# Selective scan on eight cores: states kept under GpSimd's shifted products and copied four pairs at once by ScalarE, B for VectorE's direct products taken from PSUM

### Which function is being tuned?

```python
xs = jnp.concatenate([x_hwwh, jnp.flip(x_hwwh, axis=-1)], axis=1)
x_dbl = jnp.einsum('bkdl,kcd->bkcl', xs, x_proj_w)
dts, Bs, Cs = jnp.split(x_dbl, [DT_RANK, DT_RANK + D_STATE], axis=2)
dts = jnp.einsum('bkrl,kdr->bkdl', dts, dt_w)
As = -jnp.exp(A_logs).reshape(K, d, D_STATE)
...
delta = jax.nn.softplus(dts + dt_bias[None, :, :, None])
...
def step(h, inp):
    d_t, x_t, B_t, C_t = inp
    dA = jnp.exp(d_t[..., None] * As)
    h = dA * h + (d_t * x_t)[..., None] * B_t[:, :, None, :]
    y = jnp.einsum('bkdn,bkn->bkd', h, C_t)
    return (h, y)
```

### Which lines change?

GpSimd's product with C is written one column to the left of the state it reads, in a buffer one column wider, so the last column of h survives; ScalarE copies it for four pairs at once. To have the last column always at the right end, the reversed directions now read x and write y backwards, and no scan runs backwards. GpSimd no longer waits for the state copy but for the scan itself. GpSimd makes the direct products of pairs 0, 2, 4, 6; VectorE those of 8, 10, 12, 14, with B spread over the partitions by a matmul into `ps_p`, which then holds B until the fourteenth pair. VectorE multiplies softplus(dt) by x instead of GpSimd, from PSUM, and ScalarE copies softplus(dt) to SBUF. The softplus takes three VectorE operations per half instead of four. Eight buffers h instead of seven; rows are projected two pieces ahead instead of three.

```diff
...
-POOL_N = (2, 4, 6, 10, 14)
+POOL_N = (0, 2, 4, 6)
...
-HR = 7
+HR = 8
+SAVED = 4
+ROW_BUFS = 2
...
+LOG_SLACK = 2.0 ** -21
...
-        b_tok = [p.sb(f"b_tok{s}", [P, TILES, NS]) for s in range(3)]
+        rows = [xd[:, s, :] for s in range(ROW_BUFS)]
+        b_tok = [p.sb(f"b_tok{s}", [P, TILES, NS]) for s in range(2)]
...
-        relu = p.sb("relu", [P, 2, CH])
+        relu = p.sb("relu", [P, CH])
         delta = p.sb("delta", [P, 2, CH])
...
-        b_rep = p.sb("b_rep", [P, 2, CH])
-        h = [p.sb(f"h{s}", [P, 2, CH]) for s in range(HR)]
-        state = p.sb("state", [P, 2, PAIRS])
+        b_rep = p.sb("b_rep", [P, CH])
+        states = p.sb("h", [P, HR, 2, 1 + CH])
+        h = [states[:, s, :, 1:1 + CH] for s in range(HR)]
+        hc = [states[:, s, :, 0:CH] for s in range(HR)]
+        state = p.sb("state", [P, PAIRS, 2])
...
             k, c = divmod(t, CB)
-            c = c if k < 2 else CB - 1 - c
-            part = slice(c * ROWS, (c + 1) * ROWS)
+            part, along = slice(c * ROWS, (c + 1) * ROWS), slice(None)
+            if k >= 2:
+                first = N // WW - 1 - c * ROWS
+                part, along = slice(first, first - ROWS if first >= ROWS else None, -1), slice(None, None, -1)
...
             x = t * PAIRS + n
             if x >= HR:
                 eng.wait_ge(y_summed, 2 * (x - HR) + 2)
+                eng.wait_ge(state_saved, (x - HR) // SAVED + 1)
             eng.wait_ge(u_loaded[q], 16 * QN * (t + 1))
-            eng.wait_ge(b_loaded[hf], 16 * (t + 1))
-            return eng.tensor_tensor(h[x % HR][:, :, :], u_rep[:, q], halves(b_rep[:, hf, :], 2), ALU.mult)
+            if n in POOL_N:
+                eng.wait_ge(b_loaded, 16 * (t + 1))
+                weight = b_rep[:, :]
+            else:
+                eng.wait_ge(b_spread, t + 1)
+                weight = ps_p[:, :]
+            return eng.tensor_tensor(h[x % HR], u_rep[:, q], halves(weight, 2), ALU.mult)
...
@@ -670,16 +681,28 @@
                     pe.wait_ge(rows_ready, t + 1)
                     if t or half:
                         pe.wait_ge(delta_ready, 2 * t + half)
-                    pe.matmul(ps_p[:, :], dtw[:, t // CB, half * P:(half + 1) * P], rows[t % 2][2 * NS:XD, :],
+                        pe.wait_ge(u_ready, 2 * t + half)
+                    if t >= 2 and half == 0:
+                        pe.wait_ge(dbx_ready, dve_before(t - 1, 0))
+                    pe.matmul(ps_p[:, :], dtw[:, t // CB, half * P:(half + 1) * P], rows[t % ROW_BUFS][2 * NS:XD, :],
                               start=True, stop=True).then_inc(dt_ready, 1)
 
+                def spread_b(t):
+
+                    last = 2 * min(t + 2, T)
+                    pe.wait_ge(u_ready, last)
+                    pe.wait_ge(delta_ready, last)
+                    pe.wait_ge(spread_ready, 1)
+                    pe.matmul(ps_p[:, :], spread,
+                              rows[t % ROW_BUFS][0:2 * NS, :], start=True, stop=True).then_inc(b_spread, 1)
+
                 def turn_u(t, part):
 
-                    pe.wait_ge(u_ready, t + 1)
+                    pe.wait_ge(u_ready, 2 * t + 2)
                     if part:
                         pe.wait_ge(u_tok_ready, 2 * t + 1)
...
                 def prepare(n, t):
                     if n == 3 and t + 1 < T:
                         expand_dt(t + 1, 1)
-                    if n == 8 and t + 2 < T:
+                    if n == 7:
+                        spread_b(t)
+                    if n == 15 and t + 2 < T:
                         expand_dt(t + 2, 0)
                     if n in (9, 11) and t + 1 < T:
                         turn_u(t + 1, (9, 11).index(n))
-                    if n == 13 and t + 3 < T:
-                        project(t + 3)
-                    if n == 15 and t + 3 < T:
-                        turn_b(t + 3)
+                    if n == 12 and t + 2 < T:
+                        project(t + 2)
+                    if n == 14 and t + 2 < T:
+                        turn_b(t + 2)
...
@@ -727,7 +752,7 @@
                     hf, q = place_of(n)
                     for f in range(2):
                         part = (q + QUADS // 2 * f) % QUADS
-                        pe.matmul(ps_y[part * DB:(part + 1) * DB, f, :], cm("sum4"), h[x % HR][:, f, :],
+                        pe.matmul(ps_y[part * DB:(part + 1) * DB, f, :], cm("sum4"), hc[x % HR][:, f, :],
                                   start=False, stop=(n >= PAIRS - KINDS * QUADS + KINDS * q + 1)).then_inc(y_summed, 1)
...
@@ -779,27 +803,28 @@
                 def copy_rows(t):
 
                     act.wait_ge(xd_ready, t + 1)
+                    if t >= ROW_BUFS:
...
+                        act.wait_ge(dt_ready, 2 * (t - ROW_BUFS + 1))
+                        act.wait_ge(b_spread, t - ROW_BUFS + 1)
+                    act.activation(rows[t % ROW_BUFS], ps_u[0:XD, :], ACT.Copy).then_inc(rows_ready, 1)
+
...
                     act.wait_ge(dt_ready, 2 * t + half + 1)
-                    if t:
-                        act.wait_ge(delta_ready, 2 * t + half - 1)
-                    act.activation(relu[:, half, :], ps_p[:, :], ACT.Relu,
+                    if t or half:
+                        act.wait_ge(sum_ready, 2 * t + half)
+                    act.activation(relu[:, :], ps_p[:, :], ACT.Relu,
                                    bias=dt_bias(t, half)).then_inc(relu_ready, 1)
 
...
+                def copy_delta(t, half):
+
+                    act.wait_ge(u_ready, 2 * t + half + 1)
+                    act.activation(delta[:, half, :], ps_p[:, :], ACT.Copy).then_inc(delta_ready, 1)
+
+                def save(x):
+
+                    n = x % PAIRS
+                    act.wait_ge(scanned, 2 * (x + SAVED))
+                    act.activation(state[:, n:n + SAVED, :], states[:, x % HR:x % HR + SAVED, :, CH],
+                                   ACT.Copy).then_inc(state_saved, 1)
...
                 def prepare(n, t):
-                    if n == 0 and 0 < t < T - 2:
-                        copy_b(t + 2)
-                    if n == 1 and t + 1 < T:
+                    if n == 0 and t + 1 < T:
                         log_dt(t + 1, 0)
                         square_dt(t + 1, 0)
+                    if n == 3 and t + 1 < T:
+                        copy_delta(t + 1, 0)
                     if n == 4 and t + 1 < T:
                         relu_dt(t + 1, 1)
                         abs_dt(t + 1, 1)
+                        exp_dt(t + 1, 1)
                     if n == 5 and t + 1 < T:
-                        exp_dt(t + 1, 1)
                         log_dt(t + 1, 1)
-                    if n == 6 and t + 1 < T:
                         square_dt(t + 1, 1)
-                    if n == 9 and t + 2 < T:
+                    if n == 7 and t + 1 < T:
+                        copy_delta(t + 1, 1)
+                    if n == 13 and t + 2 < T:
+                        copy_rows(t + 2)
+                    if n == 14 and t + 2 < T:
+                        copy_b(t + 2)
+                    if n == 15 and t + 2 < T:
                         relu_dt(t + 2, 0)
                         abs_dt(t + 2, 0)
-                    if n == 11 and t + 2 < T:
                         exp_dt(t + 2, 0)
-                    if n == 14 and t + 3 < T:
-                        copy_rows(t + 3)
...
@@ -918,6 +955,8 @@
                                 act.wait_ge(scanned, v - RING + 1)
                             act.activation(da[v % RING][:, :], d_rep[:, q, f, :], ACT.Exp,
                                            scale=neg_a[:, t // CB, f, n:n + 1]).then_inc(da_ready, 1)
+                        if n % SAVED == 1 and x >= SAVED + 1:
+                            save(x - SAVED - 1)
                         if n == PUT and t:
                             put_y(t - 1)
...
-                def small_or_log(t, half):
+                def near_zero(t, half):
+
+                    v = 2 * t + half
+                    dve.wait_ge(sq_ready, v + 1)
+                    dve.scalar_tensor_tensor(ps_p[:, :], poly[:, half, :], 13.0 / 16.0, ps_p[:, :],
+                                             ALU.add, ALU.mult).then_inc(near_ready, 1)
+
+                def log_or_near(t, half):
 
                     v = 2 * t + half
                     dve.wait_ge(ln_ready, v + 1)
-                    dve.wait_ge(sq_ready, v + 1)
-                    dve.scalar_tensor_tensor(delta[:, half, :], ps_p[:, :], 0.02, delta[:, half, :],
-                                             ALU.is_lt, ALU.add).then_inc(far_ready, 1)
-                    dve.scalar_tensor_tensor(ps_p[:, :], poly[:, half, :], 13.0 / 16.0, ps_p[:, :],
-                                             ALU.add, ALU.mult).then_inc(near_ready, 1)
-
-                def join_delta(t, half):
+                    dve.wait_ge(near_ready, v + 1)
+                    dve.scalar_tensor_tensor(ps_p[:, :], delta[:, half, :], LOG_SLACK, ps_p[:, :],
```

(139 more changed lines are left out.)

20 lines of the change are left out of this document (9 added, 11 removed).

### What does the profiler show before the change?

The page is one execution under the profiler, slowest core; times in us unless marked ns, Lnnn a source line. Parts: engine busy times, 40 slices in busy tenths (PEclk is TensorE's granted clock), DMA queues, the critical chain, the costliest instruction groups (busy, mean ns, idle before and its releaser), DMA issues. The chain is left out here.

```text
span 3741.4 us, 40096 instructions; the slowest of 8 cores (3664.7 to 3741.4 us)
## 1 busy us (share of the span) xinstructions
PE 2768.9 (74%) x12271; PEld 1505.6 (40%) x12271; DVE 2982.6 (80%) x3581; ACT 2414.7 (65%) x3781; POOL 1717.6 (46%) x745
## 2 busy tenths in 40 slices
PE   5667676766666666667666667879999999987776
PEld 2222222222222222222222222538989899873323
DVE  7768989888888888888888866667888787857884
ACT  2266666666666666666666643537777777737994
POOL 3168888888888888888888860000000000000001
PEclk8777878777877777777777777788898898977998
DMA  4053434342525352534343410005576656640000
GB/s 161 32 117 75 114 73 115 70 114 70 117 71 114 75 114 75 113 75 110 79 104 85 100 45 9 1 25 91 90 106 89 98 95 99 95 57 6 1 1 6
DMA packets 160726, 288.46 MB, mean 77 GB/s; under 512 B 23128, under 2 KB 98264, under 8 KB 158688
## 3 DMA queue, kind: packets, MB, share of 16 engines
q1 hardware_dynamic: 160512, 285.90, 36.8%
HBM read 140.58 MB, written 11.01 MB: 41 GB/s over the span
## 5 line engine op out<-in xcount | busy, mean ns | idle before, releaser
L1046 POOL TENSOR_TENSOR h<-h,c_rep 128x1024 f32<-128x1024 f32 x512 | 1207.1, 2358 | 366.6 <-DVE state L976 366.6
L2555 POOL TENSOR_TENSOR gpart<-glate 128x256 f32<-128x256 f32 x8 | 5.8, 724 | 1503.0 <-ACT glate L2510 1502.4
L1008 DVE TENSOR_TENSOR_SCAN h<-ps_da,state,h 128x512 f32<-128x512 f32 x448 | 567.9, 1268 | 138.2 <-issue 103.9
L713 PE MATMUL ps_inflow<-common_sb,ub_tok 128*128 128x128 f32 x2048 | 407.2, 342 | 334.9 <-DVE h L1008 328.8
L1008 DVE TENSOR_TENSOR_SCAN h<-da_sb,state,ps_inflow 128x512 f32<-128x512 f32 x448 | 563.3, 1266 | 80.6 <-ACT ps_da L919 71.7
L730 PE MATMUL ps_y<-h,common_sb 128*32 128x512 f32 x2048 | 588.5, 752 | 47.7 <-POOL h L1046 47.7
L713 PEld LDWEIGHTS ps_inflow<-common_sb,ub_tok 128*128 128x128 f32 x2048 | 279.4, 172 | 675.0 <-DVE h L1008 382.0
L919 ACT ACTIVATE da_sb<-d_rep,neg_a 128x512 f32<-128x512 f32 x512 | 355.4, 716 | 300.2 <-DVE h L1008 298.0
L875 ACT ACTIVATE ub_tok<-u_rows,b_tok 128x256 f32<-128x256 f32 x1024 | 451.5, 495 | 3.6
L1994 ACT ACTIVATE v_hi<-s_ps_v 128x512 fp32r<-128x512 f32 x512 | 305.8, 599 | 186.2 <-PE s_ps_v L1930 177.6
L919 ACT ACTIVATE ps_da<-d_rep,neg_a 128x512 f32<-128x512 f32 x512 | 340.9, 684 | 107.6 <-DVE h L1008 105.4
(11 more groups left out here) (355 smaller groups left out, 4718.6 us busy)
## 6 DMA issues: line engine op xcount, KB each, us to landing
d_rep<-delta SPq DMA_DIRECT2D x512, 128.0 KB, 3.8
xt<-poly SPq DMA_DIRECT2D x512, 128.0 KB, 3.6
phi_in<-phi_table SPq DMA_DIRECT2D x256, 256.0 KB, 5.0
c_rep<-staged_bc SPq DMA_DIRECT2D x128, 256.0 KB
b_rep<-staged_bc SPq DMA_DIRECT2D x64, 256.0 KB
xt<-in_x_cm_dram SPq DMA_DIRECT2D x8, 512.0 KB, 8.2
m_plus<-in_m_plus_dram SPq DMA_DIRECT2D x4, 1024.0 KB, 6.0
m_minus<-in_m_minus_dram SPq DMA_DIRECT2D x4, 1024.0 KB, 9.2
```

Of the source, the lines that this page charges most:

```text
L713: mm = pe.transpose(ps_r[f][:, i * P:(i + 1) * P], ub[hf][:, i, f * QUADS + q, :], identity)
L1008: dve.tensor_tensor_scan(h[x % HR][:, f, order], da[v % RING][:, order], inflow, start, ALU.mult, ALU.add).then_inc(scanned, 1)
L1046: pool.tensor_tensor(h[x % HR][:, :, :], h[x % HR][:, :, :], halves(c_rep[:, g, :], 2), ALU.mult).then_inc(hc_ready, 1)
```

### What were the times without the change?

| | |
|---|---|
| time, median of 3 runs | 3699.75 us |
| profiled execution, slowest core (core 6) | 3741.4 us |
| spans of the 8 cores | 3664.7 to 3741.4 us |
| busy over the span: TensorE, VectorE, ScalarE, GpSimd | 74%, 80%, 65%, 46% |
| 800 to 1200 us (in the scan): TensorE, VectorE, ScalarE, GpSimd | 264.83, 344.03, 273.13, 329.24 us of 400 |
| 1200 to 1600 us: the same | 265.62, 353.74, 272.44, 329.69 us of 400 |
| VectorE's four softplus operations of a half, mean, 1000 to 1600 us | 657, 678, 700, 691 ns |
| VectorE's scans waiting, 300 to 2100 us: for "issue", for ScalarE, for GpSimd | 116.2, 72.5, 36.6 us |

### Did it help?

Faster: a run takes 4.4% less time than it did.

The kernel takes 3531.97 us, the median of 4 runs (3523.26 to 3600.83), against 3694.89 us for the kernel before on the same chips: the ratio is 0.9557, 95% interval 0.953 to 0.9584. It is faster by 4.4%, 163 us, where 300 us were forecast, and the time lies above the forecast range of 3330 to 3490 us. In some runs the cores of one or both dies show a lower granted clock than in the others and the program takes 2 to 3% longer, as in the run of 3600.83 us; ratios and the ranges of the experiments leave such runs out.

A forecast was written before the change was run, and what follows sets the result against it. VectorE was taken to bound a piece: 48.5 us of work, plus waits of some 3 and 1 to 2 us, gives 53 us, 9.4 less than before; 32 times, 300 us off 3700. Predicted 3400 us, range 3330 to 3490.

The forecast's parts named there:

- the sum of the hand-overs: VectorE's waits in a piece: some 3 us near the fifth and sixth pair, another 1 to 2 us for GpSimd's products.
- The prediction's price: State copies leaving VectorE: 16 times 0.2 us a piece net of overlap with scans, and the long copies' 0.9 us besides.
- The sum for VectorE: Work a piece: scans 38.4 us, four products 4.8, six small operations 3.9, two weighings 1.4, together 48.5 us.
- B from PSUM: VectorE's direct products: with B read from PSUM they should stay near 1.2 us, against 2.08 us on average before.
- The fifth and sixth pair: VectorE waits some 3 us there while ScalarE does ReLU, Abs, Exp, Ln and Square between two pairs' exponentials.
- GpSimd's crowd of products: GpSimd's four direct products crowd into seven pairs, costing another 1 to 2 us a piece.
- The way to the other side: ScalarE and TensorE become a ring of waits of 14 us a piece; kernel ends at 3780 us; slower: chance 0.01.

### Why the prediction had the direction right and the size wrong

**The main cause of the miss: the waits.** The forecast was 48.5 us of work and 4.5 us of waits for VectorE in a piece of 16 pairs, 53 us in all; the trace after has 48.2 us of work and 10.2 us of waits, 58.4 us. The step that failed is the sum of the hand-overs: 5.4 of the 10.2 us stand ahead of the second pair, where it had nothing. The change moved Ln and Square of the next piece's softplus from behind the second pair's exponentials to before them, on ScalarE. Both write tiles that DMAs are replicating, and the last of these transfers land while the first pair is being scanned or just after; ScalarE waited 30.5 us for them at Ln and 17.1 us at Square in 600 us, some ten pieces. With tiles of their own for Ln and Square the kernel took 3370.5 us, where the same kernel without those tiles took 3525.9 us: 155 us, more than the 132 us that the prediction was off. (To make room for the two tiles both of these kernels leave out one load of B and one of C in each piece, which alone changed the time by under 10 us; they show the price of the wait and are not finished kernels.) Waits for transfers are not in the prediction at all, though ScalarE waited 15.0 us at Square and 3.8 us at Ln in the same 600 us before; there the second pair's exponentials were already done. The new order alone does not make the stop either: in a run with this order and the state copies back on VectorE, which had 61.4 us of work a piece, the wait ahead of the second pair was 0.1 us.

**The copies were the main gain.** Taking the state copies off VectorE is the main cause of the 4.4%. In the trace before, a copy between the two scans of a pair delayed the second by 0.34 us on average, 5.5 of the 6.8 us of work that left a piece. With the copies alone put back on VectorE the kernel took 3699 us and up against 3532 us, no less than before the change. The prediction's price, 0.2 us net for each copy and 0.9 us more for the long ones, had the right mechanism for the old order. In the new order a copy of two elements took 940 ns on average, because four of five are issued with about one microsecond of GpSimd's product still to run; so that run says more than what the copies cost before. What lets GpSimd start at the end of a scan is the product written one column to the left; what keeps VectorE from paying for it is that the copies left.

**VectorE's work was sized well, GpSimd's was not.** The sum for VectorE gave 48.5 us a piece against 48.2 measured (55.0 before), and this is not luck: scans every 1.2 us, direct products of 1.20 us and small operations of about 0.7 us are each close to what was put in. GpSimd was given 20 operations of 2.35 us, 47 us; the shifted product with C took 2.18 us, which makes 44.3 us. It did not bound the piece, so the time did not show it.

**B from PSUM was given a share it did not earn.** The step was: a product with both operands in SBUF takes 2.1 to 2.5 us beside GpSimd, one with an operand in PSUM 1.2. With both operands in SBUF again, VectorE's product took 1.34 us on average and the kernel 3535 to 3547 us, at most half a per cent more. Which of the two waits is decided by who starts first: VectorE's product now starts about 0.2 us ahead of GpSimd's, and GpSimd's was drawn out from 2.18 to 3.01 us, where it had time. The Trainium skill, on the page SBUF — State Buffer, section "SBUF: two separate sides", says that the pair of ports shared by the two engines is an exclusive lock, taken for the whole instruction by whichever starts first, and that on VectorE's side two-port modes need it, and two SBUF inputs against a GpSimd instruction that reads SBUF; the traces agree in both directions: 3.01 against 2.18 us for GpSimd held by a product, and 1.26 us for a copy of two elements that ended with GpSimd's product.

**The fifth and sixth pair.** About 3 us were forecast there, for ScalarE's softplus steps between two pairs' exponentials; it is 4.4 us, and ScalarE was not what came last. The sixth pair's exponential ended 2.9 us before its scan, TensorE's transposes 0.2 us before it; they stand in TensorE's queue behind the softplus matmul (which waits for ScalarE's copy of softplus(dt)), identity matmuls of 3.8 us and a sum. The trace before has the same stop, 2.9 us, with the transposes last as well, so that the 3 us came near was luck. With the sums and the putting away of y one pair later, TensorE's part got shorter, ScalarE's longer, the stop stayed at 4.5 us and the kernel was slightly slower (3551 and 3559 us). What it would take to remove this stop is open.

**GpSimd's crowd of products cost nothing.** The forecast had 1 to 2 us a piece for four direct products in seven pairs; the waits ahead of these four pairs are 0.3 us a piece together, and the 5.0 us that VectorE waited for GpSimd's products before are gone. That the weighing of x left GpSimd explains the stop ahead of the eleventh pair, by the trace before: the 2.86 us of it stood between two products with C and the late direct product. The run that gave GpSimd that pair's product again had no stop there, but it lost 222 us by late transfers and so gave GpSimd time; this is supported, not settled.

**The way to the other side did not add up.** It had 14 us of waits a piece and ended at 3780 us; with the 48.5 us of work 14 us make 62.5 us a piece, which is the prediction's own 62.4 us for the kernel before, so about 3700 us.

### What carries over to other kernels?

When an engine that bounds a stage gets faster, look at every wait of its suppliers that harms nothing in the trace before, above all for DMAs that still read a tile about to be rewritten, and at what is moved behind such a wait: here the same order cost 0.1 us a piece with 61.4 us of work on VectorE and 5.4 us with 48.2 us. Two small temporary tiles, where there is room for them, may be worth about as much as the whole change was (155 and 163 us here). A tiny copy between SBUF tiles on VectorE can cost what is left of GpSimd's running instruction (0.14 us alone, 1.26 us for one that ended with GpSimd's product), so it is the first thing to give to ScalarE. Where two engines exclude each other, ask which is released first by the semaphore; here the order mattered more than the operand's place.

### What was not expected of the hardware?

GpSimd's product with C, which now writes one column to the left of what it reads, takes 2179 ns where the product in place took 2358 ns; its direct products stayed at 2.35 us. The runs do not show why. And VectorE's copy of 128x2 elements ranged from 0.14 us alone to 2.30 us beside GpSimd.
